# Cross-attention and FP4 feed-forward: q from two products of fp16 pairs, and x's low half ahead of the third h product

## The chip, the cores and the metric

The kernel runs on one core of one Trainium2 chip. The metric is the device time of one execution in microseconds (us); lower is better. Beside it stands the profile of one execution, which says for each engine when each instruction ran, how long, and what it had waited for. The engines are TensorE (PE, with its weight loads as PEld), VectorE (DVE), ScalarE (ACT), GpSimd (POOL) and SyncE (SP), which issues most of the DMAs.

## What is computed

x has 4 x 2048 rows of 512 values, the context 4 x 77 rows of 512. The two halves of the layer are, in the reference's own terms:

```python
x = x + xattn(layernorm(x), ctx, ctx, mask, Wq, bq, Wk, bk, Wv, bv, Wo, bo)
x = x + ffn(layernorm(x), w_gate, w_up, w_down)

# xattn: 16 heads of 32
q = Q @ Wq.T + bq;  k = K @ Wk.T + bk;  v = V @ Wv.T + bv
scores = where(mask, q @ k.T / sqrt(32), -1e9)
o = softmax(scores) @ v @ Wo.T + bo

# ffn: every operand goes through fp4_quant_dequant (blocks of 16, E2M1 grid)
h = silu(fp4(x) @ fp4(w_gate).T) * (fp4(x) @ fp4(w_up).T)      # 1408 wide
y = fp4(h) @ fp4(w_down).T
```

The result must be close to one in float32, so the kernel splits each operand of a product into two 16-bit halves. Where a value is kept as a bf16 high half and a bf16 remainder, three products are summed (high x high, high x low, low x high: `PRODUCTS`, L100). Where both operands are fp16 and the pair is scaled by `SPLIT` = 64 in a certain way, two products are enough (`PAIRS`, L101): the high half holds 63/64 of the value, the low half the rest of it.

## The kernel before

All semaphores, waits and orders are written out by hand. There are 64 tiles of 128 rows. A weight stage (about 76 us) transposes Wk, the context, Wv, Wq, Wo and the quantised w_down on PE, splits each in halves (high on ACT, low on DVE), and makes k and v, which go out to DRAM and come back for each batch. The list `plan` gives the order of these fills; PSUM's 8 banks are taken in turn. Between fills ACT runs twelve scans (`scan`, L1074), which sum the squares of w_down, w_gate and w_up from buffers that SP loads one after the other (`scan_rows`). Their norms give power-of-two scales (`norm_total`, `norm_floor`, `norm_inverse`, `weight_unit`, L1418 to L1447), which ACT waits for (`w_scaled`) ahead of the first w_down fill. A second stage, up to about 200 us, quantises and transposes w_gate and w_up and runs the first tiles between, in an order spelled out for each engine.

Then comes a pipeline, `tiles` (L308), of 60 steps (s = 1 to 60, the middle ones in a loop). A step works on seven tiles at once, a stage of each. The roles are e = s-2 (down product, output), d = s-1 (quantising h), f = s (gate and up products, silu, h), a = s+1 (output projection, second norm, quantising x), b = s+2 (weighted values), n = s+3 (q, scores, softmax) and m = s+4 (first norm). Four tiles of f's work are chunks of 352 columns (`h_chunk`, `silu_chunk`). Each engine goes through its own `step` in its own fixed order, so an instruction that waits holds up all that stands behind it:

- PE (L910): `queries` for n, `clear_scores`, gate/up chunk 0 of f (waits for the transposed x, `xqT_loaded`, and for the last h chunk of the step before, `h_done`), `scores`, projection, down product, gate/up chunk 1, weighted values, chunks 2 and 3.
- ACT (L1224): q high, mask, first norm, codes of h, silu 0 and the 16 exponentials, probabilities of the first pair, second norm, silu 1, codes of x, `probabilities_high(n, 1)`, then `o_high(b)`, `silu_chunk(f, 2)`, `xq_high(a)`, `probabilities_again(n, 1)`, `h_high(d)`, silu 3.
- DVE (L1688): first norm, the scales of h and its division (L1495), q low, maxima, residual, second norm, h chunk 0, rescaling of h, probabilities low, output; then the scales of x (`top(xj)`, L1459, to `divide(xj)`, L1495), h chunk 1, `sums_inverse` and `normalised(b)` (L1628), `snap(xj)` (L1502), `rescale(xj)` (L1506), probabilities low of the second pair, `half_low` of o, h chunk 2, `half_rest` of xq (L1411), `half_rest` of h (L1411, 1408 wide) and h chunk 3.
- SP: among others the transposing DMAs, in the order `xq_transposed(a)`, `o_transposed(b)`, `h_transposed(d)`, probabilities 1.

`queries` (L867) makes q for four groups of heads; each group is one product for the bias and 4 x 3 products of 128 columns.

Of the kernel before, what the change touches and what calls it, by code (L numbers as in the profile page):

```python
# [27 lines left out]
X_GAIN = 256.0  # L28
H_GAIN = 2048.0
# [44 lines left out]
def xattn_fp4_ffn_kernel(nc, x, ctx, mask, wq, bq, wk, bk, wv, bv, wo, bo, w_gate, w_up, w_down, out):  # L74
# [27 lines left out]
    DOWN, GATE_UP = 0, 1  # L102
# [12 lines left out]
    with ExitStack() as es:  # L115
# [21 lines left out]
        wqT = sb("wqT", [P, 2, KC, D], BF16)  # L137
# [7 lines left out]
        ident_b = sb("ident_b", [P, P], BF16)  # L145
        ones_b = sb("ones_b", [3 * QUAD, P], BF16)
# [11 lines left out]
        xnT, qT, oT = (t_room[:, n] for n in range(3))  # L158
        xqT = t_room[:, 3].bitcast(F16)
        xqT_last = xnT.bitcast(F16)  # L160
        halves = sb("halves", [P, 3, 2, D], BF16)
        xn_h, o_h = (halves[:, n] for n in range(2))
# [37 lines left out]
        squares = sb("squares", [P, len(SCANS)])  # L200
        norm_one = sb("norm_one", [P, 2])
        norm_all = sb("norm_all", [P, 2])
        ones_f = sb("ones_f", [P, P])
        half_exp = sb("half_exp", [P, 2])
        w_unit = sb("w_unit", [P, 2])
        w_high, w_full, w_back = (sb(f"w_{n}", [P, 2]) for n in ("high", "full", "back"))
        h_floor = sb("h_floor", [P, 1])
        out_back = sb("out_back", [P, 1])
        norm_ps = q_bank[:, 0:2]
# [5 lines left out]
        for size in (w_size, w_size, c_size, k_size, v_size, w_size):  # L215
# [22 lines left out]
        (consts_done, biases_done, bq_ready, prep_ps, prep_hi, prep_lo,  # L238
         bk_ready, w_val, w_code, w_snap, w_quant, w_ps, w_hi, w_lo) = (sem(n) for n in (
             "consts_done biases_done bq_ready prep_ps prep_hi prep_lo "  # L240
# [43 lines left out]
        fill_scale = [SM_SCALE, 1.0, 1.0, 1.0]  # L284
        raw_sems = [wk_loaded, wv_loaded, wq_loaded, wo_loaded]
# [34 lines left out]
        def _(sp):  # L320
# [47 lines left out]
            sp.wait_ge(prep_lo, KEYS_DONE)  # L368
# [229 lines left out]
        def _(pool):  # L598
# [18 lines left out]
            own.did(pool.tensor_copy(ident_b[:], ident[:]), consts_done, 1)  # L617
# [31 lines left out]
            def norm_inverse(kind):  # L649
                pool.wait_ge(norm_ready, kind + 1)  # L650
                own.did(pool.tensor_tensor(norm_all[:, kind:kind + 1], norm_all[:, kind:kind + 1],
                                           half_exp[:, kind:kind + 1], ALU.pow), norm_root, kind + 1)

            for i in range(KC):
                for half in range(2):
                    weight_end(half, HALF, 2 * i + half + 1,
                               *((prep_ps, fills.index(("down", (i - 1, half + 1))) + 1) if i else ()))

                if i == 0:
                    pool.wait_ge(bias_loaded, 16 * 2)  # L660
                    split_bv()
                    pool.wait_ge(bq_loaded, 16)
                    split_bq()
                    norm_inverse(DOWN)
            norm_inverse(GATE_UP)
# [104 lines left out]
        def _(pe):  # L770
# [10 lines left out]
            def norm_sum(kind):  # L781
                pe.wait_ge(norm_summed, kind + 1)
                pe.matmul(norm_ps[:, kind:kind + 1], ones_f[:], norm_one[:, kind:kind + 1],
                          start=True, stop=True).then_inc(norm_ps_done, 1)

            for n, (kind, what) in enumerate(fills):
                ps = bank[n % 8]
                at_least(pe, prep_lo, n - 7)
                if kind == "weight":
                    which, _, kc = what  # L790
                    if which not in waited:
                        waited.add(which)
                        pe.wait_ge(raw_sems[which], 16)
# [24 lines left out]
                elif kind == "down":  # L818
                    i, m = what
                    if i == 0 and m == 0:  # L820
                        pe.wait_ge(prep_lo, 8)
                        norm_sum(DOWN)
# [13 lines left out]
            norm_sum(GATE_UP)  # L836
# [110 lines left out]
            pe.wait_ge(bq_ready, 1)  # L947
            queries(0, range(GROUPS))
# [104 lines left out]
        def _(act):  # L1053
# [20 lines left out]
            def scan(n):  # L1074
# [3 lines left out]
                else:  # L1078
                    act.wait_ge(scan_loaded[n % 2], 16 * (n // 2))
                at_least(act, scanned, n)  # L1080
                act.activation(scan_out, scan_room[n], ACT.Square,
                               accum_out=squares[:, n:n + 1]).then_inc(scanned, 1)

# [5 lines left out]
            for kind, what in plan:  # L1089
# [33 lines left out]
                if n in scan_after:  # L1123
                    scan(scan_after[n])
                n += 1
# [98 lines left out]
            def step(e, d, f, a, b, n, m):  # L1224
# [176 lines left out]
        def _(dve):  # L1401
# [6 lines left out]

            def rest(dst, whole, high, signal, value):
# [8 lines left out]
            def norm_total(kind, first, last):  # L1418
                dve.wait_ge(scanned, last)
                own.did(dve.tensor_reduce(norm_one[:, kind:kind + 1], squares[:, first:last], AX_X, ALU.add),  # L1420
                        norm_summed, kind + 1)

            def norm_floor(kind):

                dve.wait_ge(norm_ps_done, kind + 1)
                own.did(dve.tensor_scalar(norm_all[:, kind:kind + 1], norm_ps[:, kind:kind + 1], NORM_FLOOR, None,
                                          ALU.max), norm_ready, kind + 1)

            def weight_unit(kind, gain):

                one = slice(kind, kind + 1)
                dve.wait_ge(norm_root, kind + 1)
# [7 lines left out]
                if kind == DOWN:  # L1440
                    own.did(dve.tensor_scalar(w_back[:, one], w_back[:, one], 1.0 / (W_GAIN * gain), None, ALU.mult),
                            w_scaled, kind + 1)
                else:
# [4 lines left out]
                            w_scaled, kind + 1)  # L1448
# [92 lines left out]
            for kind, what in plan:  # L1541
# [4 lines left out]
                if kind == "round":  # L1546
                    if what == 1:
                        norm_total(DOWN, 0, KC)
                    for job in weight_jobs(w_sc, HALF, 2 * what):
                        weight_sum(job, 2 * what)  # L1550
                    if what == 1:
                        norm_floor(DOWN)
                        weight_unit(DOWN, H_GAIN)
# [6 lines left out]
                if kind == "weight":  # L1560
                    which, dst, kc = what
                    own.did(dve.scalar_tensor_tensor(dst[:, LO, kc, :], ps[:], fill_scale[which], dst[:, HI, kc, :],
                                                     ALU.mult, ALU.subtract), prep_lo, n + 1)
# [18 lines left out]
                n += 1  # L1582
            own.restart()
# [104 lines left out]
            def step(e, d, f, a, b, n, m):  # L1688
# [18 lines left out]
                if m is not None:  # L1707
                    half_low(xn_h, xn, xn_hi, xn_lo, m)
# [44 lines left out]
            norm_total(GATE_UP, KC, len(SCANS))  # L1753
            weight_front(0)
            norm_floor(GATE_UP)
# [3 lines left out]
            weight_unit(GATE_UP, X_GAIN)  # L1759
# [3 lines left out]
            half_low(xn_h, xn, xn_hi, xn_lo, 0)  # L1763
# [5 lines left out]
            half_low(xn_h, xn, xn_hi, xn_lo, 1)  # L1769
# [18 lines left out]
            half_low(xn_h, xn, xn_hi, xn_lo, 2)  # L1788
# [31 lines left out]
            half_low(xn_h, xn, xn_hi, xn_lo, 3)  # L1820
# [52 lines left out]
            half_low(xn_h, xn, xn_hi, xn_lo, 4)  # L1873
# [109 lines left out]
```

## Time and profile before

| what | value |
|---|---|
| median of 3 runs (lowest, highest) | 1689.78 us (1688.87, 1690.37) |
| the profiled execution | 1687.9 us, of which the span is 1686.1 us |
| PE busy | 1458.9 us (87%), 15235 instructions |
| PE weight loads | 936.0 us (56%) |
| DVE busy | 1488.0 us (88%), 2436 instructions |
| ACT busy | 1263.8 us (75%), 2415 instructions |
| POOL busy | 393.8 us (23%) |
| chain that ended last | DVE 37%, ACT 33%, issue 18%, DMA 4%, PE 3% |

The chain is followed back from the last instruction, at each step to what released it; "issue" in it is time in which an engine waited for nothing that the profile shows. A busy share is an average over the stages; two engines stand near 90% here and neither share says by itself which of them sets the pace.

### The profile page before, as it was taken

What the parts mean: (1) busy time and instruction counts of PE and PEld (TensorE: products, weight loads), DVE (VectorE), ACT (ScalarE), POOL (GpSimd) and SP (SyncE); (2) the same over time, 40 slices, a digit from 0 to 9 for tenths busy, and PEclk for the clock granted to TensorE, in tenths of its full rate; (3) what the DMA queues carried; (4) which work ended last, traced back from release to release, by engine and by line L of the source; (5) the groups of instructions that cost most, each with busy time, mean ns of one, the idle gap of its engine ahead of it and who ended that gap; (6) DMA issues with size and microseconds to landing.
All of it is one profiled execution on the core that took longest, in us unless ns stands there. A gap on an engine that the chain in (4) does not pass through costs nothing.

```text
span 1686.1 us, 43867 instructions
## 1 busy us (share of the span) xinstructions
PE 1458.9 (87%) x15235; PEld 936.0 (56%) x15300; DVE 1488.0 (88%) x2436; ACT 1263.8 (75%) x2415; POOL 393.8 (23%) x635
## 2 busy tenths in 40 slices
PE   3655799999999999999999999999999999999686
PEld 3343455665556555566555666556665566655443
DVE  5799699999999999999999999999999999999775
ACT  4666677788777887778877788777787777887531
POOL 5232222222222222222222122221212212122120
PEclk7876899999999999999999999999999999999999
DMA  7545687777786777777777767787777777677624
GB/s 250 198 127 121 120 167 167 160 162 176 165 179 160 162 173 172 168 158 160 174 178 172 157 160 167 173 173 156 166 169 177 173 159 161 161 178 163 141 74 95
DMA packets 718018, 272.71 MB, mean 162 GB/s; under 512 B 667578, under 2 KB 669526, under 8 KB 717982
## 3 DMA queue, kind: packets, MB, share of 16 engines
q1 hardware_dynamic: 716814, 272.06, 70.3%
q10 hardware_dynamic: 1168, 0.20, 0.1%
q8 instruction: 19, 0.31, 0.1%
q14 instruction: 17, 0.14, 0.0%
HBM read 73.75 MB, written 34.86 MB: 64 GB/s over the span
## 4 chain that ended last, share of the span: by engine, by line
DVE 37%; ACT 33%; issue 18%; DMA 4%; PE 3%; another core or an unknown queue 1%; DVEq 1%; ACTq 1%; SPq 1%; POOL 0%; POOLq 0%
ACT probs L1147 12%; DVE h_room L1495 7%; DVE h_sc L1459 6%; ACT h_room L1213 5%; ACT p_h L1170 5%; ACT L1147 5%; DVE h_room L1648 4%; ACT silu_g L1141 3%; DVE h_sc L1491 3%; ACT q_room L1205 3%; DVE x_sc L1459 3%; DVE q_room L1628 3%; DVE ln_stats L1612 2%; PE psum L777 2%
## 5 line engine op out<-in xcount | busy, mean ns | idle before, releaser
L851 PE MATMUL psum<-wguT,t_room 128*128 128x352 f16 x4096 | 647.5, 314 | 94.5 <-DMA t_room<-halves 78.5
L851 PEld LDWEIGHTS psum<-wguT,t_room 128*128 128x128 f16 x4096 | 392.5, 98 | 318.5 <-issue 86.7
L777 PE MATMUL psum<-wdT,ph_room 128*128 128x512 f16 x1408 | 317.6, 382 | 8.5 <-DMA ph_room<-h_room 4.3
L1147 ACT ACTIVATE probs<-psum,neg_max 128x77 f32<-128x77 f32 x1024 | 234.8, 350 | 4.9 <-DVE neg_max L1654 4.2
L777 PEld LDWEIGHTS psum<-wdT,ph_room 128*128 128x128 f16 x1408 | 138.3, 98 | 177.4 <-issue 9.4
L686 POOL TENSOR_TENSOR io_room<-io_room,bo_all 128x512 f32<-128x512 f32 x64 | 82.6, 1290 | 595.9 <-DVE h_room L1648 568.7
L777 PE MATMUL psum<-t_room,wqT 128*128 128x128 bf16 x3072 | 198.4, 221 | 0.0
L777 PEld LDWEIGHTS psum<-t_room,wqT 128*128 128x128 bf16 x3072 | 187.8, 99 | 3.0
L777 PE MATMUL psum<-woT,t_room 128*128 128x512 bf16 x704 | 166.5, 386 | 12.2 <-issue 10.1
L1141 ACT ACTIVATE silu_g<-psum,w_back 128x352 f32<-128x352 f32 x256 | 139.7, 546 | 21.6 <-PE psum L851 20.7
L1065 ACT ACTIVATE h_code<-h_room 128x1408 f16<-128x1408 bf16 (+2 forms) x94 | 107.6, 1151 | 62.1 <-DVE h_room L1495 62.1
L1187 ACT ACTIVATE io_room<-io_room,ln_shift,ln_rstd 128x512 f32<-128x512 f32 x64 | 52.2, 815 | 128.7 <-POOL ln_shift L676 128.7
L1648 DVE TENSOR_TENSOR h_room<-psum,silu_g 128x352 f32<-128x352 f32 x256 | 132.9, 519 | 12.8 <-ACT silu_g L1141 12.6
L1411 DVE SCALAR_TENSOR_TENSOR h_room<-h_room 128x1408 f16<-128x1408 f16 x64 | 104.0, 1625 | 26.0 <-ACT h_room L1213 26.0
L676 POOL TENSOR_SCALAR ln_shift<-ln_mean_var,ln_rstd 128x1 f32<-128x1 f32 x128 | 117.6, 919 | 12.6
L777 PEld LDWEIGHTS psum<-woT,t_room 128*128 128x128 bf16 x768 | 71.0, 99 | 85.2 <-issue 6.3
L672 POOL TENSOR_TENSOR ln_var_eps<-ln_mean_var,eps 128x1 f32<-128x1 f32 x128 | 25.0, 196 | 395.7 <-DVE ln_mean_var L1678 338.3
L1406 DVE TENSOR_TENSOR p_h<-probs,p_h 128x624 bf16<-128x624 f32 x128 | 103.9, 812 | 15.2 <-ACT p_h L1164 15.1
L1506 DVE TENSOR_TENSOR h_room<-h_code,h_sc 128x1408 f32<-128x1408 f16 x64 | 104.0, 1625 | 6.8 <-DVE h_code L1502 0.5
L1176 ACT CAST t_room<-psum 128x512 bf16<-128x512 f32 x64 | 37.5, 586 | 89.2 <-PE psum L777 89.2
L1495 DVE SCALAR_TENSOR_TENSOR h_room<-h_room,h_sc 128x1408 f32<-128x1408 f32 x64 | 103.2, 1612 | 0.1
L1459 DVE TENSOR_REDUCE h_sc<-h_room 128x88 f32<-128x1408 f32 x64 | 102.6, 1603 | 0.1
(135 smaller groups left out, 2295.8 us busy)
## 6 DMA issues: line engine op xcount, KB each, us to landing
io_room<-in_x_dram SPq DMA_DIRECT2D x128, 256.0 KB, 2.9
x_scratch<-x_new SPq DMA_DIRECT2D x64, 256.0 KB, 2.1
x_cur<-x_scratch SPq DMA_DIRECT2D x64, 256.0 KB, 2.7
out_dram<-io_room SPq DMA_DIRECT2D x64, 256.0 KB, 2.0
t_room<-halves SPq DMA_TRANSPOSE x192, 3.4
raw<-in_L_ffn_w_down_dram SPq DMA_DIRECT2D x4, 704.0 KB, 6.8
raw<-in_L_ffn_w_gate_dram SPq DMA_DIRECT2D x11, 256.0 KB, 2.6
raw<-in_L_ffn_w_up_dram SPq DMA_DIRECT2D x11, 256.0 KB, 2.9
```

The costliest lines, as they stand in the source:

```text
L676: own.did(pool.tensor_scalar(shift, mean_var[:, 0:1], rstd, -1.0, ALU.mult, ALU.mult), done, value)
L777: ins = pe.matmul(dst, left(i), right(j), start=first and n == 0, stop=last and n == len(terms) - 1)
L851: ins = pe.matmul(ps[:, 0:CW], left[:, i, kc, :], wguT[:, which, j, kc, cols], start=(kc == 0 and i == HI), stop=(kc == KC - 1 and i == LO))
L1065: act.activation(dst, truncated(val), ACT.Copy, scale=CODE_SCALE).then_inc(done, 1)
L1141: act.activation(silu_g[:, c % 2, :], gate_ps[c][:, 0:CW], ACT.Silu, scale=w_back[:, GATE_UP:GATE_UP + 1]).then_inc(silu_done, 1)
L1147: ins = act.activation(probs[:, h, 0:KEYS], score_ps[:, r, g, :], ACT.Exp, bias=neg_max[:, h:h + 1])
L1406: return own.did(dve.tensor_tensor(dst, ps, high, ALU.subtract), signal, value)
L1411: return own.did(dve.scalar_tensor_tensor(dst, high, 1.0 - SPLIT, whole, ALU.mult, ALU.add), signal, value)
L1459: step_of(job, dve.tensor_reduce(job.sc[:, 0, 0:job.nb], blocks(job.src), AX_X, ALU.max, apply_absolute_value=True))
L1495: step_of(job, dve.scalar_tensor_tensor(blocks(job.val), blocks(job.src), job.gain * TIES_DOWN, spread(job.sc, 2, job.nb), ALU.mult, ALU.m ...
L1506: step_of(job, dve.tensor_tensor(blocks(job.res), blocks(job.code), spread(job.sc, row, job.nb), ALU.mult), job.done)
L1648: own.did(dve.tensor_tensor(h[:, c * CW:(c + 1) * CW], up_ps[c][:, 0:CW], silu_g[:, c % 2, :], ALU.mult), h_done, f * CHUNKS + (c + 1))
```

## The change

Wq's halves, `xn_h` and `xnT` become fp16, and `queries` uses `PAIRS`, 4 x 2 products for a group. For that, Wq needs a scale: ACT sums its squares in two halves after scan 3, its norm is worked out together with that of w_down, and ACT multiplies all of the raw Wq by the scale, right after it has waited for `w_scaled`, ahead of the first w_down fill. Wq's transposes now wait for that. The scale is undone in k: DVE multiplies `k_room` (128 x 2464 bf16) by the inverse, and SP's store of k waits for it. The bias row's ones are scaled too. POOL makes an extra 128 x 128 matrix that nothing reads.

In the pipeline, xq's halves move ahead of silu 2 and h chunk 2, and o's halves go behind these; SP's order isn't touched. The diff, cut to its core:

```diff
+Q_GAIN = 32.0
-    DOWN, GATE_UP = 0, 1
+    DOWN, QUERY, GATE_UP = 0, 1, 2
+    EARLY, LATE = slice(DOWN, QUERY + 1), slice(GATE_UP, GATE_UP + 1)
...
-        wqT = sb("wqT", [P, 2, KC, D], BF16)
+        wqT = sb("wqT", [P, 2, KC, D], F16)
...
-        fill_scale = [SM_SCALE, 1.0, 1.0, 1.0]
-        raw_sems = [wk_loaded, wv_loaded, wq_loaded, wo_loaded]
+        fill_scale = [SM_SCALE, 1.0, 1.0 / SPLIT, 1.0]
+        raw_sems = [(wk_loaded, 16), (wv_loaded, 16), (wq_scaled, 1), (wo_loaded, 16)]
...
-            sp.wait_ge(prep_lo, KEYS_DONE)
+            sp.wait_ge(k_scaled, 1)
             sp.dma_start(k_scratch.rearrange("b p w -> p b w"), k_all.rearrange("p b s g k -> p b (s g k)")).then_inc(kv_stored, 16)
...
             def queries(n, groups):
...
                         ins = split_product(q_bank[:, g * P:(g + 1) * P], lambda s: wqT[:, s, kc, g * P:(g + 1) * P],
-                                            lambda s: xnT[:, s, kc, :], False, kc == KC - 1)
+                                            lambda s: xnT[:, s, kc, :], False, kc == KC - 1, PAIRS)
...
+            def scan_queries():
+
+                act.wait_ge(wq_loaded, 16)
+                whole = attn_raw[2].rearrange("p n k -> p (n k)")
+                half = KC * D // 2
+                for part in range(2):
+                    if part:
+                        act.wait_ge(q_scanned, 1)
+                    act.activation(scan_out[:, 0:half], whole[:, part * half:(part + 1) * half], ACT.Square,
+                                   accum_out=squares[:, len(SCANS) + part:len(SCANS) + part + 1]).then_inc(q_scanned, 1)
...
                     if i == 0 and m == 0:
                         act.wait_ge(w_scaled, 1)
+                        act.activation(attn_raw[2], attn_raw[2], ACT.Identity,
+                                       scale=w_full[:, QUERY:QUERY + 1]).then_inc(wq_scaled, 1)
...
             def normed_high(m):
...
-                act.copy(xn_h[:, HI], xn).then_inc(xn_hi, 1)
+                act.activation(xn_h[:, HI], xn, ACT.Copy, scale=Q_GAIN * (SPLIT - 1.0)).then_inc(xn_hi, 1)
...
                 if n is not None:
                     probabilities_high(n, 1)
+                if a is not None:
+                    xq_high(a)
+                if f is not None:
+                    silu_chunk(f, 2)
                 if b is not None:
                     o_high(b)
-                if f is not None:
-                    silu_chunk(f, 2)
-                if a is not None:
-                    xq_high(a)
                 if n is not None:
                     probabilities_again(n, 1)
...
+            def xn_rest(m):
+
+                dve.wait_ge(xn_hi, m + 1)
+                own.did(dve.scalar_tensor_tensor(xn_h[:, LO], xn, Q_GAIN * SPLIT, xn_h[:, HI], ALU.mult, ALU.subtract),
+                        xn_lo, m + 1)
...
                 n += 1
+                if n == KEYS_DONE:
+                    own.after()
+                    own.did(dve.tensor_scalar(k_room, k_room, w_back[:, QUERY:QUERY + 1], None, ALU.mult), k_scaled, 1)
...
                 if m is not None:
-                    half_low(xn_h, xn, xn_hi, xn_lo, m)
+                    xn_rest(m)
...
                 if n is not None:
                     probabilities_low(n, 1)
+                if a is not None:
+                    half_rest(xq_h, xq, xq_hi, xq_lo, a)
+                if f is not None:
+                    h_chunk(f, 2)
                 if b is not None:
                     half_low(o_h, o_sb, o_hi, o_lo, b)
-                if f is not None:
-                    h_chunk(f, 2)
-                if a is not None:
-                    half_rest(xq_h, xq, xq_hi, xq_lo, a)
                 if d is not None:
                     half_rest(h_h, hq, h_hi, h_lo, d)
```

The norm helpers on DVE, POOL and PE now take a slice of kinds, so that the first total covers w_down and Wq; `weight_unit` gets two more one-column instructions there (`q_gain`, and Wq's `w_back`) ahead of `w_scaled`, and one on `ones_b` behind it.

## Rows read from the trace of the kernel before

**Rows 1.** Windows, one step: us, then busy us (instructions) by engine, PEclk, DMA, GB/s
```profile
821.52:844.87 23.35, 21.59 (x237) 13.84 (x236) 21.57 (x35) 18.78 (x36) 5.33 (x9) 1.00 0.77 170
```

**Rows 2.** Waits from 400 to 1400 us: total, times, longest us
```profile
PE psum L851 <- DMA t_room<-halves: 56.5, 43, 1.7
...
DVE h_room L1411 <- ACT h_room L1213: 14.1, 43, 0.3
```

**Rows 3.** Timeline of DVE: the first and the last 1408-wide L1411 of the 60 steps
```profile
213.13 1.62 DVE L1411 SCALAR_TENSOR_TENSOR h_room<-h_room 128x1408 f16<-128x1408 f16 x1 [0.25 <-ACT h_room L1213]
...
1589.87 1.62 DVE L1411 SCALAR_TENSOR_TENSOR h_room<-h_room 128x1408 f16<-128x1408 f16 x1 [0.25 <-ACT h_room L1213]
```

**Rows 4.** Chain that ended last, in order of time, inside one step: start, us, what
```profile
839.03 0.70 DVE q_room L1628
...
839.83 0.05 ACT halves L1201
...
840.84 0.06 ACT halves L1222
...
843.33 0.06 DVE h_room L1411
```

**Rows 5.** Timeline of DVE in the same step: start, us, line, operation, idle before it
```profile
836.38 0.69 DVE L1459 TENSOR_REDUCE x_sc<-q_room 128x32 f32<-128x512 f32 x1 [0.71 <-ACT q_room L1205]
...
839.64 0.28 DVE L1502 TENSOR_SCALAR x_code<-x_code 128x512 uint16<-128x512 uint16 x1
839.96 0.69 DVE L1506 TENSOR_TENSOR q_room<-x_code,x_sc 128x512 f32<-128x512 f16 x1
840.57 0.80 DVE L1406 TENSOR_TENSOR p_h<-probs,p_h 128x624 bf16<-128x624 f32 x1
...
843.33 1.63 DVE L1411 SCALAR_TENSOR_TENSOR h_room<-h_room 128x1408 f16<-128x1408 f16 x1 [0.33 <-ACT h_room L1213]
844.87 0.52 DVE L1648 TENSOR_TENSOR h_room<-psum,silu_g 128x352 f32<-128x352 f32 x1
```

**Rows 6.** Timeline of ACT in the same step
```profile
827.60 1.38 ACT L1065 ACTIVATE h_code<-h_room 128x1408 f16<-128x1408 bf16 x1 [0.51 <-DVE h_room L1495]
...
835.51 0.84 ACT L1205 ACTIVATE q_room<-x_new,ln_shift,ln_rstd 128x512 f32<-128x512 f32 x1
...
838.97 0.69 ACT L1164 CAST p_h<-probs 128x616 bf16<-128x616 f32 x1
839.83 0.62 ACT L1201 CAST halves<-q_room 128x512 bf16<-128x512 f32 x1 [0.17 <-DVE q_room L1628]
...
841.92 1.38 ACT L1213 ACTIVATE h_room<-h_room 128x1408 f16<-128x1408 f32 x1
```

**Rows 7.** Timeline of PE in the same step
```profile
823.34 2.56 PE L851 MATMUL psum<-wguT,t_room 128*128 128x352 f16 x16 [1.32 <-DMA t_room<-halves]
826.18 0.61 PE L892 MATMUL psum<-k_cur,t_room 32*128 32x77 bf16 x48 [0.28 <-DVE t_room L1406]
...
842.04 0.22 PE L871 MATMUL psum<-ones_b,bq_rows 96*128 96x128 bf16 x1
...
842.77 0.22 PE L871 MATMUL psum<-ones_b,bq_rows 96*128 96x128 bf16 x1
```

**Rows 8.** Timeline of ACT in the weight stage
```profile
37.00 1.74 ACT L1116 ACTIVATE wdT<-psum,w_high 128x512 f16<-128x512 f32 x3 [4.57 <-DVE w_back L1441]
...
43.80 0.52 ACT L1106 ACTIVATE wguT<-psum,bk_col 128x308 bf16<-128x308 f32 x1 [0.86 <-PE psum L777]
```

**Rows 9.** Timeline of SP in the weight stage: the store of k and the load behind it
```profile
44.92 0.40 SPq L369 DMA_DIRECT2D k_scratch<-wguT  x1
45.70 0.33 SPq L335 DMA_DIRECT2D h_room<-in_L_ffn_w_up_dram  x1
```

**Rows 10.** Lines with forms apart, 400 to 1400 us: busy us, mean ns, idle us
```profile
L1495 DVE SCALAR_TENSOR_TENSOR h_room<-h_room,h_sc 128x1408 f32<-128x1408 f32 x43 | 69.3, 1612 | 0.0
...
L1406 DVE TENSOR_TENSOR halves<-io_room,halves 128x512 bf16<-128x512 f32 x43 | 29.5, 686 | 0.0
...
L1411 DVE SCALAR_TENSOR_TENSOR halves<-halves,q_room 128x512 f16<-128x512 f16 x42 | 28.6, 681 | 0.0
...
L1502 DVE TENSOR_SCALAR h_code<-h_code 128x1408 uint16<-128x1408 uint16 x43 | 23.3, 543 | 0.0
```

**Rows 11.** Timeline of PE: the same 16 products after a longer and a shorter gap
```profile
201.74 4.11 PE L851 MATMUL psum<-wguT,t_room 128*128 128x352 f16 x16 [5.94 <-DVE h_room L1648]
...
216.46 2.56 PE L851 MATMUL psum<-wguT,t_room 128*128 128x352 f16 x16 [1.86 <-DMA t_room<-halves]
```

More of the change, by code:

```diff
@@ L157, in xattn_fp4_ffn_kernel @@
         t_room = sb("t_room", [P, 4, 2, KC, P], BF16)
-        xnT, qT, oT = (t_room[:, n] for n in range(3))
+        xnT = t_room[:, 0].bitcast(F16)
+        qT, oT = (t_room[:, n] for n in range(1, 3))
         xqT = t_room[:, 3].bitcast(F16)
-        xqT_last = xnT.bitcast(F16)
+        xqT_last = xnT
         halves = sb("halves", [P, 3, 2, D], BF16)
-        xn_h, o_h = (halves[:, n] for n in range(2))
+        xn_h = halves[:, 0].bitcast(F16)
+        o_h = halves[:, 1]
         xq_h = halves[:, 2].bitcast(F16)
@@ L616, in _ @@
             own.after()
-            own.did(pool.tensor_copy(ident_b[:], ident[:]), consts_done, 1)
+            own.did(pool.tensor_copy(ident_b[:], ident[:]))
+            own.did(pool.tensor_tensor(minus_ident[:], zeros_b[:], ident[:], ALU.subtract), consts_done, 1)
             own.restart()
@@ L647, in weight_end, with norm_inverse @@
                                            spread(w_sc[:, half], 3, width // FP4_BLOCK), ALU.mult), w_quant, at)
[L649 to L652, printed above, removed]
+            def norm_inverse(kinds):
+                which = 1 if kinds == EARLY else 2
+                pool.wait_ge(norm_ready, which)
+                own.did(pool.tensor_tensor(norm_all[:, kinds], norm_all[:, kinds], half_exp[:, kinds], ALU.pow),
+                        norm_root, which)
             for i in range(KC):
@@ L663, in _ @@
                     split_bq()
[L664 to L665 removed]
+                    norm_inverse(EARLY)
+            norm_inverse(LATE)
             own.restart()
@@ L792, in _ @@
                         waited.add(which)
-                        pe.wait_ge(raw_sems[which], 16)
+                        pe.wait_ge(*raw_sems[which])
                     for r in range(KC):
@@ L1418, in norm_total, with early_total, late_total, norm_floor @@
             def norm_total(kind, first, last):
[L1419 to L1432, printed above, removed]
+                return own.did(dve.tensor_reduce(norm_one[:, kind:kind + 1], squares[:, first:last], AX_X, ALU.add))
+            def early_total():
+                dve.wait_ge(scanned, KC)
+                norm_total(DOWN, 0, KC)
+                dve.wait_ge(q_scanned, 2)
+                norm_total(QUERY, len(SCANS), len(SCANS) + 2)
+                own.after()
+                dve.sem_inc(norm_summed, 1)
+            def late_total():
+                dve.wait_ge(scanned, len(SCANS))
+                norm_total(GATE_UP, KC, len(SCANS))
+                own.after()
+                dve.sem_inc(norm_summed, 1)
+            def norm_floor(kinds):
+                which = 1 if kinds == EARLY else 2
+                dve.wait_ge(norm_ps_done, which)
+                own.did(dve.tensor_scalar(norm_all[:, kinds], norm_ps[:, kinds], NORM_FLOOR, None, ALU.max),
+                        norm_ready, which)
+            def weight_unit(one, gain):
+                which = 1 if one == EARLY else 2
+                dve.wait_ge(norm_root, which)
                 own.did(dve.tensor_scalar(w_unit[:, one].bitcast(U32), norm_all[:, one].bitcast(U32), EXPONENT, None,
@@ L1439, in weight_unit @@
                 own.after()
-                if kind == DOWN:
-                    own.did(dve.tensor_scalar(w_back[:, one], w_back[:, one], 1.0 / (W_GAIN * gain), None, ALU.mult),
-                            w_scaled, kind + 1)
+                if which == 1:
+                    down, query = slice(DOWN, DOWN + 1), slice(QUERY, QUERY + 1)
+                    own.did(dve.tensor_scalar(q_gain[:], w_unit[:, query], W_GAIN * SPLIT * Q_GAIN, None, ALU.mult))
+                    own.did(dve.tensor_scalar(w_back[:, query], w_back[:, query], 1.0 / (W_GAIN * SPLIT * Q_GAIN), None,
+                                              ALU.mult))
+                    own.did(dve.tensor_scalar(w_back[:, down], w_back[:, down], 1.0 / (W_GAIN * gain), None, ALU.mult),
+                            w_scaled, 1)
+                    own.after()
+                    dve.wait_ge(consts_done, 1)
+                    own.did(dve.tensor_scalar(ones_b[:], ones_b[:], q_gain[0:3 * QUAD], None, ALU.mult), ones_ready, 1)
                 else:
@@ L1561, in _ @@
                     which, dst, kc = what
-                    own.did(dve.scalar_tensor_tensor(dst[:, LO, kc, :], ps[:], fill_scale[which], dst[:, HI, kc, :],
-                                                     ALU.mult, ALU.subtract), prep_lo, n + 1)
+                    if which == 2:
+                        rest(dst[:, LO, kc, :], ps[:], dst[:, HI, kc, :], prep_lo, n + 1)
+                    else:
+                        own.did(dve.scalar_tensor_tensor(dst[:, LO, kc, :], ps[:], fill_scale[which], dst[:, HI, kc, :],
+                                                         ALU.mult, ALU.subtract), prep_lo, n + 1)
                 elif kind == "ctx":
@@ L1582, in _ @@
                 n += 1
+                if n == KEYS_DONE:
+                    own.after()
+                    own.did(dve.tensor_scalar(k_room, k_room, w_back[:, QUERY:QUERY + 1], None, ALU.mult), k_scaled, 1)
             own.restart()
```

61 lines of the change are left out of this document (34 added, 27 removed).

## The prediction

> **What bounds the kernel now.** I looked first at how often a step of the pipeline comes round. The 1408-wide L1411 runs once in each of the 60 steps, and from the first to the last of them 1376.74 us pass [rows 3]: 59 spacings of 23.33 us, more than four fifths of the time. So what a step takes is the question. In one step of 23.35 us PE is busy 21.59 us and DVE 21.57 us [rows 1]. Either could be the bound, and the busy shares don't decide it.
>
> The waits look at first as if they spoke for PE: its largest is for the transposed x, 56.5 us over 43 steps or 1.3 us a step, while DVE's wait for L1213 is only 0.33 us a step [rows 2]. But a wait on an engine costs only if that engine's work is what the next step waits for. So I followed the chain inside one step, and it never touches PE. It goes DVE, ACT, DVE, ACT, and each handoff takes place at once:
>
> - A: from DVE's L1411 on h (819.98, which is 843.33 less one step of 23.35) over h chunk 3 and the scales and division of h to ACT's codes of h at 827.60, for which ACT had been idle [rows 5, 6]: 7.62 us.
> - B: ACT from there over silu 0, the exponentials and the second norm (835.51 for 0.84) to DVE's L1459 on x at 836.38, for which DVE had been idle 0.71 us [rows 5, 6]: 8.78 us.
> - C: DVE from there over x's division and h chunk 1 to the end of `normalised` (L1628) at 839.73, and ACT's `o_high` at 839.83 [rows 4, 6]: 3.45 us. ACT had been idle for it.
> - D: ACT's `o_high`, silu 2, `xq_high`, `probabilities_again` and `h_high` back to back, the last at 841.92 for 1.38, to DVE's L1411 on h at 843.33, for which DVE was idle 0.33 us [rows 5, 6]: 3.50 us.
>
> The sum is 23.35 us, the whole step. That is a closed loop, and it sets the pace. DVE's idle time and ACT's are both parts of it. PE is paced by it: it waits 1.32 us for x and 0.28 us for q's low half [rows 7].
>
> **The reordering.** The change touches the border of C and D. ACT takes the five instructions of D in the order `xq_high`, silu 2, `o_high`, `probabilities_again`, `h_high`. They are the same five, so D still takes 3.50 us. But its first now waits for another thing. `o_high` needed L1628, which ends at 839.73. `xq_high` needs `rescale(xj)` (L1506), which DVE does two instructions later: it begins at 839.96 and takes 0.69, so it ends at 840.65 [rows 4, 5]. With the same 0.10 us of handoff `xq_high` starts at 840.76. ACT is free long before (L1164 starts at 838.97 and takes 0.69 [rows 6]), and silu 2, which could have filled the gap, stands behind `xq_high`. So C grows from 3.45 to 4.38 us, and the loop from 23.35 to **24.28 us, 0.93 us more a step**.
>
> I walked DVE through the rest: probabilities low starts at 840.57 as before [rows 5] and ends with `xq_high` at about 841.4; then x's low half, h chunk 2 at 842.0, o's low half at 842.5 to 843.1, and then it waits for `h_high`, which ends at 841.92 + 0.93 + 1.38 = 844.23. DVE's idle time before L1411 on h becomes about 1.1 us in place of 0.33. No other wait is later than that one.
>
> The price over the pipeline is 59 x 0.93 = **+54.9 us**. Handoffs between DVE and ACT in these rows lie between 0.03 and 0.10 us, and records of neighbours overlap by 0.1, so I bound the 0.93 by 0.80 and 1.10: +47 to +65 us. The sixtieth step's delay is within that.
>
> **The products of q.** A group of q takes 842.77 - 842.04 = 0.73 us for 13 products [rows 7], 56 ns each. Sixteen fewer in a step are 0.90 us less of PE. x's low half is done 1.1 us earlier as well. Both come to PE ahead of gate/up chunk 0, which is where it waits. What is late next there is `h_done`: the chunk overwrites the bank that h chunk 3 reads, and that ends 844.87 + 0.52 - 843.33 = 2.06 us behind L1411's start [rows 5], against 3.36 us (823.34 - 819.98) at which chunk 0 starts now [rows 7]. So chunk 0 starts 1.2 us earlier against DVE and the scores behind it wait 1.5 us for q's low half in place of 0.28, since DVE does that at the same place of A as before. From the scores on PE stands where it stood. The gain is taken up whole by these two waits: **0 us**. If the loop were not the bound, it would be worth up to 0.90 us a step.
>
> The first norm's halves cost the same in the new form: the fp16 form of three operands takes 681 ns, the bf16 subtraction 686 [rows 10]. 0 us.
>
> **The weight stage.** Three things are new on a path. (1) ACT scales the raw Wq, 2048 wide, ahead of the first w_down fill at 37.00 [rows 8]; at 1.38 us for 1408 columns [rows 6] that is 2.0 us, with 0.2 to 0.3 us more for the small instructions of the norms ahead of it. ACT had 0.86 us of slack before keys fill 3 at 43.80 [rows 8], so that fill is late by 1.4 us and starts at 45.2. (2) DVE then scales k, 2464 wide. The trace has no such instruction; the 16-bit L1502 takes 0.543 us for 1408 columns, the 32-bit L1495 1.612 [rows 10], so it is between 0.95 and 2.8 us, and I take 0.95, as both its operand and result are 16-bit in SBUF, as L1502's are. (3) SP's store of k waits for that, and behind it in SP's queue stands the load for scan 8, which went out at 45.70, 0.78 us behind the store at 44.92 [rows 9]. The store went out 1.12 us behind that fill's start; so it now goes at 45.2 + 1.12 + 0.95 = 47.3, and the load after the store's 0.40 at 47.7: +2.0 us, or +3.9 us with the dear form of (2). The loads for the scans follow one another from there to the end of the stage, so all of it is late by this. The two scans of Wq cover themselves, as ACT is idle 4.57 us ahead of 37.00 [rows 8]; without that cover they would be about 2 us. Shorter q products in the second stage may give back up to 2 us, where DVE and loads mostly set the order; I take 0. POOL's extra matrix is made before the first weights land. Sum: **+2.0 us**, between 0 and +3.9.
>
> **The sum.** 1687.9 + 54.9 + 2.0 = 1744.8 us against the profiled execution. The median of the runs stands 1.9 us above that execution, so I predict **1747 us**, 3.4% slower.
>
> **The rivals.**
>
> *PE is the bound (faster).* If x's transpose were what holds the step, it would shrink by what PE loses: 0.90 us, so 59 x 0.90 = 53 us less, with the weight stage 1689.8 - 53 + 2.0 = 1639 us. For it speaks the 1.3 us wait; against it that A to D close to the step without PE, and that DVE alone needs 21.57 us. Even a loop without any ACT wait at `h_high` saves only 0.33 us a step, 1672 us. Chance 0.05.
>
> *The delay is absorbed (same).* ACT idles 4.6 us in a step. If `h_high` were not the last to arrive, the step would stay at 23.35 and only the weight stage would show: 1689.8 + 2.0 = 1692 us. It would need 0.9 us of slack behind `h_high`, and DVE's wait of 0.33 us for it in every step says that there is none. Chance 0.03.
>
> *TensorE's clock falls (much slower).* PE's gap ahead of chunk 0 becomes about 2.0 us, and 1.5 us ahead of the scores. [...] Chance 0.05. [...]
>
> *The change doesn't do what it says.* The products do go from 12 to 8 a group by the code, and the moved lines are in all 60 steps; this I count within the others.
>
> **How the numbers follow.** The forecast has 0.87: its own bounds are 1689.8 + 47 + 0 = 1737 and 1689.8 + 65 + 3.9 = 1759. The range should also hold handoffs that I have not seen, so I take 1732 to 1761. Rivals outside it hold 0.13. A measurement of this kernel tells some 0.2% (3.4 us) from no change. Faster by more than that 0.05, within it 0.03, slower 0.92.
>
> **What would show it.** The spacing of L1411 on h should be 24.28 us; DVE's idle time before it 1.1 us, released by ACT's L1213; ACT should wait some 1.1 us for L1506 ahead of `xq_high`; PE's wait ahead of chunk 0 should be about 2 us and name h chunk 3, not the DMA; the scores should wait 1.5 us; scan 8's load should go out near 47.7 us. I am wrong if the spacing stays at 23.35 or falls, which would mean that the loop isn't one, or if PEclk in the pipeline leaves 1.00.

## The result and the profile after

The changed kernel takes 1744.95 us in the median of 4 runs (1744.39 to 1747.14), against 1689.74 us before: a ratio of 1.033, 95% interval 1.0312 to 1.0347. It is slower by 3.3%, where 1747 us were predicted. The execution in the profile took 1747.14 us with a span of 1745.4 us, 59.3 us more than the span of before.

The engines' totals, first part of the page of the kernel after:

```profile
PE 1444.3 (83%) x14276; PEld 892.6 (51%) x14276; DVE 1494.9 (86%) x2441; ACT 1262.4 (72%) x2420; POOL 395.2 (23%) x636
```

TensorE runs nearly a thousand instructions fewer and is busy 14.6 us less; ACT does as much as before, DVE 6.9 us more. Most of the time went into idleness. Line numbers moved: L1411 is now L1443, L1213 is L1239, L1222 is L1248, L1506 is L1558, L1648 is L1706. What answers to [rows 3], the timeline of DVE at the first and the last wide L1443 of the 60 steps:

```profile
218.38 1.63 DVE L1443 SCALAR_TENSOR_TENSOR h_room<-h_room 128x1408 f16<-128x1408 f16 x1 [1.11 <-ACT h_room L1239]
...
1649.83 1.62 DVE L1443 SCALAR_TENSOR_TENSOR h_room<-h_room 128x1408 f16<-128x1408 f16 x1 [1.11 <-ACT h_room L1239]
```

That is (1649.83 - 218.38) / 59 = 24.26 us a step, against 23.33. The 59.3 us of the span divide so: the first L1443 on h comes 5.25 us later, the 59 spacings take 1431.45 us in place of 1376.74, which is +54.7, and what lies behind the last is 0.7 us shorter (95.6 against 96.2 us).

Inside a step, first the timeline of ACT of the kernel after, which answers to [rows 6]:

```profile
868.30 0.69 ACT L1190 CAST p_h<-probs 128x616 bf16<-128x616 f32 x1
870.10 0.63 ACT L1248 ACTIVATE halves<-q_room 128x512 f16<-128x512 f32 x1 [1.10 <-DVE q_room L1558]
...
872.18 1.38 ACT L1239 ACTIVATE h_room<-h_room 128x1408 f16<-128x1408 f32 x1
```

and DVE's of the same step, which answers to [rows 5]:

```profile
865.72 0.69 DVE L1511 TENSOR_REDUCE x_sc<-q_room 128x32 f32<-128x512 f32 x1 [0.71 <-ACT q_room L1231]
...
868.37 0.69 DVE L1686 TENSOR_TENSOR q_room<-psum,inv_sum 128x512 f32<-128x512 f32 x1
...
869.29 0.69 DVE L1558 TENSOR_TENSOR q_room<-x_code,x_sc 128x512 f32<-128x512 f16 x1
...
873.59 1.62 DVE L1443 SCALAR_TENSOR_TENSOR h_room<-h_room 128x1408 f16<-128x1408 f16 x1 [1.11 <-ACT h_room L1239]
```

ACT is free at 868.99 and now waits 1.10 us for x's rescaling, which ends at 869.98; before, it waited 0.17 us for o. Stretch C is 870.10 - 865.72 = 4.38 us, D is 873.59 - 870.10 = 3.49 us, both as worked out. DVE pays for it with an idle time of 1.11 us ahead of h's low half, 0.33 before.

TensorE's timeline of the kernel after shows something else that had been given only a small chance. Chunk 0 and the scores in successive steps:

```profile
608.71 3.95 PE L858 MATMUL psum<-wguT,t_room 128*128 128x352 f16 x16 [1.90 <-DVE h_room L1706]
612.79 0.74 PE L899 MATMUL psum<-k_cur,t_room 32*128 32x77 bf16 x48
632.98 2.56 PE L858 MATMUL psum<-wguT,t_room 128*128 128x352 f16 x16 [1.77 <-DVE h_room L1706]
637.07 0.61 PE L899 MATMUL psum<-k_cur,t_room 32*128 32x77 bf16 x48 [1.52 <-DVE t_room L1432]
657.25 4.24 PE L858 MATMUL psum<-wguT,t_room 128*128 128x352 f16 x16 [1.89 <-DVE h_room L1706]
661.43 0.60 PE L899 MATMUL psum<-k_cur,t_room 32*128 32x77 bf16 x48
681.52 2.56 PE L858 MATMUL psum<-wguT,t_room 128*128 128x352 f16 x16 [1.80 <-DVE h_room L1706]
```

The wait ahead of chunk 0 is for h chunk 3 and no more for the DMA, and the scores wait 1.52 us, both as predicted. But in some steps the same 16 products take about 4 us in place of 2.56. Windows on the first of these chunks give the granted clock, the third number from the end of each line:

```profile
608.71:609.65 0.94, 0.94 (x7) 0.63 (x8) 0.94 (x2) 0.00 (x0) 0.82 (x1) 1.00 0.06 15
609.75:612.66 2.91, 2.91 (x11) 1.18 (x8) 2.84 (x7) 0.50 (x1) 1.70 (x5) 0.50 1.06 240
```

So the granted clock fell from 1.00 to 0.50 one microsecond into the products, behind the gap of 1.9 us and not in it. This happened to 14 of the 59 chunks 0 of the pipeline, behind gaps of 1.8 to 2.3 us, and to none before; most gaps of 1.9 us left the clock at 1.00. Here it costs nothing: the scores behind it had 1.52 us to spare, and those steps are as long as the others, 24.28 us at most.

### The profile page after: what moved, and what is told of

Its sections match the earlier page's. It is cut to its first block, busy times and chain, and to the rows that moved or that the text cites. A ratio compares the mean times of both kernels' runs of the same rounds, so it can differ in the third digit from the quotient of the medians.

```text
span 1745.4 us, 41900 instructions
## 1 busy us (share of the span) xinstructions
PE 1444.3 (83%) x14276; PEld 892.6 (51%) x14276; DVE 1494.9 (86%) x2441; ACT 1262.4 (72%) x2420; POOL 395.2 (23%) x636
## 4 chain that ended last, share of the span: by engine, by line
DVE 39%; ACT 32%; issue 17%; DMA 4%; PE 3%; ACTq 1%; another core or an unknown queue 1%; DVEq 1%; SPq 1%; POOL 0%; POOLq 0%
ACT probs L1173 11%; DVE h_room L1547 7%; DVE h_sc L1511 5%; ACT h_room L1239 5%; ACT L1173 4%; DVE h_room L1706 4%; ACT silu_g L1167 4%; DVE h_sc L1543 3%; DVE q_room L1558 2%; ACT q_room L1231 2%; DVE x_sc L1511 2%; DVE q_room L1686 2%; ACT p_h L1196 2%; DVE ln_stats L1670 2%; ACT halves L1227 2%
## 5 line engine op out<-in xcount | busy, mean ns | idle before, releaser
L858 PE MATMUL psum<-wguT,t_room 128*128 128x352 f16 x4096 | 671.3, 322 | 128.0 <-DVE h_room L1706 124.5
L858 PEld LDWEIGHTS psum<-wguT,t_room 128*128 128x128 f16 x4096 | 400.7, 100 | 365.7 <-DVE h_room L1706 134.3
L1213 ACT ACTIVATE io_room<-io_room,ln_shift,ln_rstd 128x512 f32<-128x512 f32 x64 | 52.1, 815 | 218.4 <-POOL ln_shift L684 218.4
L785 PE MATMUL psum<-woT,t_room 128*128 128x512 bf16 x768 | 183.4, 390 | 2.2 <-DMA t_room<-halves 2.2
L1443 DVE SCALAR_TENSOR_TENSOR h_room<-h_room 128x1408 f16<-128x1408 f16 x64 | 104.0, 1625 | 71.5 <-ACT h_room L1239 71.5
L1167 ACT ACTIVATE silu_g<-psum,w_back 128x352 f32<-128x352 f32 x256 | 139.0, 543 | 24.0 <-PE psum L858 23.3
L1706 DVE TENSOR_TENSOR h_room<-psum,silu_g 128x352 f32<-128x352 f32 x256 | 132.7, 519 | 15.0 <-ACT silu_g L1167 14.9
L785 PE MATMUL psum<-t_room,wqT 128*128 128x128 f16 x2048 | 141.4, 222 | 0.0
L785 PEld LDWEIGHTS psum<-t_room,wqT 128*128 128x128 f16 x2048 | 130.6, 100 | 3.0
L1558 DVE TENSOR_TENSOR h_room<-h_code,h_sc 128x1408 f32<-128x1408 f16 x64 | 104.0, 1625 | 6.5
L899 PE MATMUL psum<-k_cur,t_room 32*128 32x77 bf16 x3072 | 41.2, 200 | 71.3 <-DVE t_room L1432 67.8
```

The costliest lines, as they stand in the source:

```text
L785: ins = pe.matmul(dst, left(i), right(j), start=first and n == 0, stop=last and n == len(terms) - 1)
L858: ins = pe.matmul(ps[:, 0:CW], left[:, i, kc, :], wguT[:, which, j, kc, cols], start=(kc == 0 and i == HI), stop=(kc == KC - 1 and i == LO))
L1167: act.activation(silu_g[:, c % 2, :], gate_ps[c][:, 0:CW], ACT.Silu, scale=w_back[:, GATE_UP:GATE_UP + 1]).then_inc(silu_done, 1)
L1443: return own.did(dve.scalar_tensor_tensor(dst, high, 1.0 - SPLIT, whole, ALU.mult, ALU.add), signal, value)
L1558: step_of(job, dve.tensor_tensor(blocks(job.res), blocks(job.code), spread(job.sc, row, job.nb), ALU.mult), job.done)
L1706: own.did(dve.tensor_tensor(h[:, c * CW:(c + 1) * CW], up_ps[c][:, 0:CW], silu_g[:, c % 2, :], ALU.mult), h_done, f * CHUNKS + (c + 1))
```

## The experiments

The theory: the reordering alone makes the loop DVE, ACT, DVE, ACT 0.93 us longer. The rivals: the products or the clock are the cause; TensorE is the bound. Each kernel was timed beside the kernel before on its own chip; ratios are to that.

**e1: the products without the reordering.** Both engines get their old order back:

```diff
                 if n is not None:
                     probabilities_high(n, 1)
-                if a is not None:
-                    xq_high(a)
+                if b is not None:
+                    o_high(b)
                 if f is not None:
                     silu_chunk(f, 2)
-                if b is not None:
-                    o_high(b)
+                if a is not None:
+                    xq_high(a)
```

and the same on DVE with `half_rest` of xq and `half_low` of o.

> The changed kernel with the old order of the four moved instructions in ScalarE's and VectorE's steps; the eight products of a q group, Wq's scale and k's scale stay. Loop theory (the 0.93 us a step come from the reordering alone): L1443 on h comes every 23.33 us again, 59 x 0.93 = 55 us come back, 1744.9 - 55 = about 1690 to 1694 us; TensorE waits about 2.2 us a step for x. Rival, the products or TensorE's clock are the cause: the spacing stays near 24.27 us and the time above 1730 us. Rival, TensorE is the bound and the reordering only hid it: with 0.90 us less work a step the time falls to about 1640 us.

It took 1706.99 us, ratio 1.0116 (1.0099 to 1.0133): 38 us come back, not 55. The spacing says why: 36 of 59 are 23.3 us as the theory has it, and 23 are some 0.8 us longer, 18 us in all. TensorE and DVE in one of the longer steps and the next, timelines of e1:

```profile
431.67 3.74 PE L858 MATMUL psum<-wguT,t_room 128*128 128x352 f16 x16 [2.22 <-DMA t_room<-halves]
435.34 0.97 PE L899 MATMUL psum<-k_cur,t_room 32*128 32x77 bf16 x48
...
455.44 2.56 PE L858 MATMUL psum<-wguT,t_room 128*128 128x352 f16 x16 [1.44 <-DMA t_room<-halves]
458.56 0.61 PE L899 MATMUL psum<-k_cur,t_room 32*128 32x77 bf16 x48 [0.56 <-DVE t_room L1432]
```

```profile
428.28 1.63 DVE L1443 SCALAR_TENSOR_TENSOR h_room<-h_room 128x1408 f16<-128x1408 f16 x1 [0.33 <-ACT h_room L1239]
439.23 0.69 DVE L1728 TENSOR_TENSOR x_new<-psum,io_room 128x512 f32<-128x512 f32 x1 [1.28 <-PE psum L785]
...
452.36 1.62 DVE L1443 SCALAR_TENSOR_TENSOR h_room<-h_room 128x1408 f16<-128x1408 f16 x1 [0.58 <-ACT h_room L1239]
```

With 0.90 us less of q, TensorE waits 2.22 us for x's transpose instead of 1.32. Behind such a gap the granted clock falls in some steps (here from 1.00 to 0.50, 1.2 us into chunk 0), chunk 0 takes 3.74 us and the scores 0.97, and now there is no slack in front of the scores to hide it: DVE waits 1.28 us for the projection ahead of the residual. So eight products in place of twelve make this order slower, by way of the clock. The rival that the clock matters was right here in part; that TensorE is the bound was wrong by 67 us.

**e8: e1 with the gap filled.** The cause was still an inference from rows, so the gap was closed with idle work:

```diff
+                    for extra in range(7):
+                        pe.matmul(head_ps[extra % 4][:, 0:GROUPS * KEYS], zeros_b[:],
+                                  zeros_b[:, 0:1].to_broadcast([P, GROUPS * KEYS]), start=True, stop=True)
                     clear_scores()
```

> e1_old_order with seven idle products of 308 columns (0.13 us each, zeros into banks that are cleared right behind) put ahead of the clearing products, so that TensorE's gap ahead of chunk 0 goes from 2.2 to about 1.3 us. The computation is unchanged. Theory (in e1 the clock fell in that gap in about 23 of 59 steps, and each of them was 0.8 us longer): the granted clock stays at 1.00 in the pipeline, every step is 23.33 us, 1707 - 17 = 1690 us, although TensorE has more work. Rival, the longer steps of e1 come from something else (the transposes, the order): 1707 us or more.

1691.81 us, ratio 1.002 (1.001 to 1.0031). TensorE in a step of e8, its timeline:

```profile
428.67 2.56 PE L858 MATMUL psum<-wguT,t_room 128*128 128x352 f16 x16 [1.23 <-DMA t_room<-halves]
431.56 0.61 PE L899 MATMUL psum<-k_cur,t_room 32*128 32x77 bf16 x48 [0.34 <-DVE t_room L1435]
```

No chunk 0 of the 59 is slow, no spacing is longer, and the mean is 23.33 us. Seven idle products a step won back 15 us, and the granted clock from 400 to 1400 us is 1.00 where e1 has 0.97. That settles that the gap, by the clock, is what e1 paid for in its loop. The 3 to 4 us that are left against before are near the 2.3 us by which the first wide L1443 (215.43 us, 213.13 before) comes late.

**e2: the reordering without the products.** The kernel before with the four instructions moved as in the change.

> The kernel before with the reordering alone; twelve products, bf16, no scales. Loop theory: 24.27 us a step, as TensorE has room for its 0.90 us more in the waits of 1.8 and 1.5 us, and without the 4.3 us that the changed kernel loses ahead of the pipeline: 1744.9 - 4.3 = 1741 us. Rival, the products or the clock: 1690 us, as before. Rival, TensorE is the bound: x comes to it 1.1 us earlier, so below 1690 us.

1742.76 us, ratio 1.0324 (1.0306 to 1.0341), spacing 24.25 us. The reordering alone is worth all of the loss: 1742.76 - 1687.8 = 55.0 us against 54.9 worked out. Its DVE timeline has the same wait as the changed kernel:

```profile
868.79 1.62 DVE L1411 SCALAR_TENSOR_TENSOR h_room<-h_room 128x1408 f16<-128x1408 f16 x1 [1.11 <-ACT h_room L1213]
```

The two parts are not additive. The products' part of the change costs 1706.99 - 1687.8 = 19 us in the old order (e1). In the new, where the scores' slack hides the clock, it is 1744.95 - 1742.76 = 2 us at most: the kernel before, beside which each of the two was timed, differs by 1.9 us as well, and the ratios 1.033 and 1.0324 can't be told apart.

**e3 and e4: one engine at a time.** e3 is the changed kernel with the old order on ACT alone, e4 with the old order on DVE alone.

```diff
e3, ACT's step:
-                    xq_high(a), silu_chunk(f, 2), o_high(b)
+                    o_high(b), silu_chunk(f, 2), xq_high(a)
e4, DVE's step:
-                    half_rest(xq_h, ...), h_chunk(f, 2), half_low(o_h, ...)
+                    half_low(o_h, ...), h_chunk(f, 2), half_rest(xq_h, ...)
```

> The changed kernel with ScalarE in the old order and VectorE in the new. Loop theory: only ScalarE's order makes the loop longer, since its first instruction of that stretch then waits for the normalised o and not for x's rescaling. VectorE's x low half waits a little for xq_high, 23.33 us a step, 1690 to 1694 us. If VectorE's order were the cause: 24.27 us a step.

> The changed kernel with ScalarE in the new order and VectorE in the old. Loop theory: 24.27 us a step, about 1745 us, though x's low half now waits behind o's and reaches TensorE 2 us later than in the changed kernel: the scores have 1.5 us of slack and chunk 0 waits for h chunk 3 anyway. If VectorE's order were the cause: 23.33 us a step, 1692 us.

e3 took 1688.05 us in one run, the kernel before 1687.8 beside it; its spacing is 23.35 us. So ACT's order is the whole cause, and DVE's move of x alone is free. Where DVE is moved and ACT isn't, x reaches TensorE earlier: the gap ahead of chunk 0 is mostly 1.3 us and 1.1 us are left ahead of the scores, so the clock trouble of e1 is gone too (granted clock 1.00 from 400 to 1400 us; one of 59 spacings is longer).

e4 took 1771.32 us in one run, 26 us above its expectation. The 24.28 us steps are there, but 27 of 59 are more than 0.4 us longer, up to 25.9, and the mean is 24.68. Timeline of TensorE in e4, two steps:

```profile
665.80 2.56 PE L858 MATMUL psum<-wguT,t_room 128*128 128x352 f16 x16 [2.57 <-DMA t_room<-halves]
668.48 0.61 PE L899 MATMUL psum<-k_cur,t_room 32*128 32x77 bf16 x48
690.06 4.87 PE L858 MATMUL psum<-wguT,t_room 128*128 128x352 f16 x16 [3.29 <-DMA t_room<-halves]
694.87 0.85 PE L899 MATMUL psum<-k_cur,t_room 32*128 32x77 bf16 x48
```

x's low half comes last there, the gap grows to 3.3 us, and the scores' slack is used up. In the second of these steps the granted clock is 0.50 all through chunk 0, from 690.06 to 694.9 us. Steps with a gap of 3.3 us in which the clock stays at 1.00 still take 24.28 us. The expectation had counted on that slack and on a full clock.

**e10: DVE's new order on the kernel before.** Twelve products, no scales.

> The kernel before with VectorE's new order alone (x's low half first), ScalarE's order old, twelve products. Loop theory: 23.35 us a step, the same as before: VectorE waits a little for xq_high and x comes to TensorE 0.6 us earlier, where nothing of the loop waits. 1688 us, within 0.2% of before; with e3 this says that the eight products are worth nothing in this loop. Rival, TensorE's wait for x still counts for something: below 1680 us.

1687.44 us, ratio 0.999 (0.998 to 1.0), spacing 23.32 us. With e3 at 23.35 us the four fewer products of a group are worth nothing in this loop, in either direction, once the gap is short.

**e9: the scaling left out.** e3 without these, and without the waits for them:

```diff
-                        act.activation(attn_raw[2], attn_raw[2], ACT.Identity,
-                                       scale=w_full[:, QUERY:QUERY + 1]).then_inc(wq_scaled, 1)
...
-                    own.did(dve.tensor_scalar(k_room, k_room, w_back[:, QUERY:QUERY + 1], None, ALU.mult), k_scaled, 1)
```

> e3 (the changed kernel with ScalarE's old order) without ScalarE's scaling of Wq and without VectorE's scaling of k, whose waits go too; these two parts of the computation are left out, the squares of Wq stay. Prediction's working: these two hold the load for scan 8 back, so it goes out at about 45.8 instead of 47.9 us and all behind it comes 2.0 to 2.6 us earlier: about 1686 us against 1688 for e3. Rival: the pipeline's start is set by the second stage and its clock, and these 2 us are taken up there: 1688 us.

1688.38 us, ratio 0.9994 (0.9982 to 1.0006): not told apart from e3, nor from before. The load for scan 8, which went out at 47.63 us in e3, goes at 46.88 here, only 0.8 us earlier, in the timeline of SP of e9:

```profile
46.10 0.40 SPq L375 DMA_DIRECT2D k_scratch<-wguT  x1
46.88 0.33 SPq L341 DMA_DIRECT2D h_room<-in_L_ffn_w_up_dram  x1
```

But the two traces are not alike just there. The 48 products of k, which the store of k needs, in PE's timeline of e3 and of e9:

```profile
37.00 6.90 PE L785 MATMUL psum<-wguT 128*128 128x308 bf16 x48
36.90 8.05 PE L785 MATMUL psum<-wguT 128*128 128x308 bf16 x48
```

From 37 to 45 us the granted clock is 0.94 in e3 and 0.80 in e9. Before, the same products take 6.82 us, and the 1.2 us more of e9 match the 1.2 us by which its load is later than that of before (45.70). So at this load nothing speaks against the prediction's path. By the end of the weight stage, though, e9 is no earlier than the changed kernel (its first division of the second stage starts at 80.59 us, against 80.68), and its time is that of e3. What the two scalings cost in the end stays open.

**e5, e6 and e7: the loop made shorter.** If the loop sets the pace, taking instructions out of it must pay where cutting TensorE's work did not. ACT's two `probabilities_again` stand in stretches B and D, and nothing in the same step needs them. e5 is e3 with the first one moved, e6 has both, and in both SP's transpose of pair 0 goes to the end:

```diff
ACT's step:
                     exponentials_second(n, range(2, GROUPS))
-                    probabilities_again(n, 0)
...
-                    probabilities_again(n, 1)        (e6)
                 if d is not None:
                     h_high(d)
+                    probabilities_again(n, 1)        (e6)
                 if f is not None:
                     silu_chunk(f, 3)
+                    probabilities_again(n, 0)
SP's step:
-                    probabilities(n, 0)
                 if a is not None:
                     xq_transposed(a)
...
                     probabilities(n, 1)
+                    probabilities(n, 0)
```

> e3 with probabilities_again(n, 0) moved behind silu 3, so that ScalarE reaches the second norm 0.59 us earlier, and SyncE's transpose of that pair behind those of h and of the other pair. Loop theory: this instruction stands in stretch B of the loop and nothing in the step needs it, so the step falls by up to 0.59 us, to 22.76 us, and the time to 1688 - 59 x 0.59 = 1653 us. Rival, TensorE or the transposes set the pace as well: the step stays above 23.2 us, 1680 us or more.

> e5 with probabilities_again(n, 1) moved behind h_high, so that it leaves stretch D. D is then 0.59 us shorter on ScalarE, but VectorE's own instructions between the normalised o and L1443 on h take 3.4 us, so only about 0.2 us more is won: 22.5 us a step, about 1641 us. Rival as for e5.

e5: 1663.93 us in one run, spacing 22.86 us. It saves 0.49 us a step and not 0.59, since DVE now reaches the scales of x without idle time. e6: 1650.61 us, ratio 0.9776 (0.9759 to 0.9792), spacing 22.63 us. Both are 10 us above what was expected: the steps are 0.1 us longer, and from the last step's low half of h to the end e5 and e6 need 97.8 and 95.4 us, where e3 needs 92.7. In e6's DVE timeline two waits of the loop are gone, the one ahead of the scales of x (0.71 us before) and the one ahead of h's low half:

```profile
827.45 1.62 DVE L1444 SCALAR_TENSOR_TENSOR h_room<-h_room 128x1408 f16<-128x1408 f16 x1
...
843.23 0.69 DVE L1512 TENSOR_REDUCE x_sc<-q_room 128x32 f32<-128x512 f32 x1
```

e7 asks whether the shorter loop makes the products worth their scales: the kernel before, twelve products, with DVE's order and both moves of e6.

> The kernel before (twelve products, bf16, no scales) with VectorE's new order and both moves of e6. If TensorE's 0.90 us a step matter once the loop is shorter, it is slower than e6 by up to 0.5 us a step (TensorE's 21.6 us busy and its waits then nearly fill 22.5 us): 1641 to 1670 us. If they still don't, it is faster than e6 by the 3 to 4 us that the scales cost ahead of the pipeline: 1638 us.

1648.19 us, ratio 0.9755 (0.9736 to 0.9774), spacing 22.62 us: the same step as e6. By its median this is the fastest kernel of the study, though its interval overlaps e6's. It has none of the products' part of the change. From 400 to 1200 us of e6 and of e7, windows:

```profile
400.00:1200.00 800.00, 736.97 (x7713) 457.03 (x7714) 763.03 (x1203) 666.56 (x1267) 189.24 (x320) 1.00 0.77 173
```

```profile
400.00:1200.00 800.00, 769.16 (x8274) 488.50 (x8273) 762.95 (x1201) 668.34 (x1278) 189.39 (x319) 1.00 0.77 173
```

DVE is busy 95% of the time in both, and TensorE with twelve products 96%. TensorE's extra work still fits; the third product of each three is free there.

## Why the prediction held, point by point

- **The loop and its border.** A to D were right, and so was the price: 0.93 us a step worked out, 24.26 - 23.33 = 0.93 measured, 54.7 us against 54.9. e2 shows it alone, e3 and e4 that it is ACT's order. DVE's idle time of 1.1 us (1.11), ACT's of 1.1 us (1.10), TensorE's waits of 2 and 1.5 us (1.77 to 1.90, and 1.52) came as named.
- **The products at 0 us.** Right for the two changes together within 2 us, but the reason was incomplete, and the sentence that they would be worth up to 0.90 us if the loop were not the bound missed the other sign. The working saw the gap ahead of chunk 0 and took the full clock for granted. In the old order the same change of the products costs 19 us (e1), 15 of which filling the gap brings back (e8).
- **The clock.** The prediction gave 0.05 to a fall of the clock. In [rows 11] the 16 products take 2.56 us behind a gap of 1.86 us, at a granted clock of 1.00, and 4.11 us behind one of 5.94 us, at 0.61 on average, and the gap that was worked out, about 2.0 us, is near the shorter one. The clock fell in 14 of 59 steps, behind gaps of 1.8 to 2.3 us. So the working failed here, and by the prediction's own sign: PEclk is 0.98 from 400 to 1400 us, where it was to stay at 1.00. The forecast stood only because the scores' 1.5 us of slack, worked out under another heading, took it; as the slack had not been set against the clock, that is luck. The whole difference of those two rows, 1.55 us, in each step would have been too high a price even where the slack is gone: e1's slow steps are 0.8 us longer and only 23 of 59; three steps of e4, with the granted clock at 0.50 through the whole chunk, are 1.6 us longer. One row tells little about the next gap of its length: in e1 the clock fell behind gaps of 2.2 us in 23 of 59 steps and not each time, and in e8, with the wait filled, in none.
- **The weight stage.** The load for scan 8 was put at 47.7 us and went out at 47.93, ACT's scaling took the 2.00 us put down, and k's 0.86 us where 0.95 was put down. Two misses offset each other on the way: the store of k went out at 46.86 where 47.3 was worked out, and the load 1.07 us behind it, where 0.40 was put down although [rows 9] has 0.78. But the pipeline started 5.25 us later, of which 0.93 is step 1's own delay; the 4.3 us left are twice the term of +2.0. About 2.6 us were there by the end of the weight stage (DVE's first division of the second stage is at 80.68 us, 78.04 before). The rest came in the second stage, where 0 was put down: the projection of tile 0 takes 5.30 us in place of 4.26, at a granted clock of 0.50 in place of 0.59. But this isn't fixed: with the same code there e1 takes 4.26 us for it, at 0.64, and starts the pipeline at 215.12 us, 2.0 us later than before. Why the clock differs from one execution to the next stays open.
- **The end.** Assumed unchanged, it was 0.7 us shorter.

That the number came out so near is in part luck. For the profiled execution 1744.8 us was worked out and it took 1747.14, 2.3 us more. To get the median the prediction added 1.9 us, but here the median, 1744.95 us, stands 2.2 us below the profiled execution. The two misses have opposite signs.

## What to carry to other kernels

Look for the loop that closes over several engines: handoffs without slack whose stretches add up to the spacing of the steps. An order that hands one engine its data earlier is paid on the engine whose next instruction now waits for a later result, so for each moved instruction ask what its first wait was, and what it is now. Taking work off an engine that wasn't in the loop gained nothing here, and on TensorE it could lose: behind the longer gap its granted clock fell from 1.00 to 0.50 in some steps (23 of 59 in e1), so see first what slack stands behind the gap; instructions of the loop that nobody in the step needs are where the gain was.

## What the runs showed of the hardware

- TensorE's granted clock fell from 1.00 to 0.50 at gaps of mostly 1.9 us (the changed kernel, 14 of 59 steps) and 2.2 us (e1, 23 of 59), and not in other steps with the same gap. In the changed kernel it fell mostly 0.2 to 1.0 us after the products behind the gap had begun. With the gaps of mostly 1.2 to 1.4 us of e8 and of the kernel before it did not fall in any of the steps.
- Idle products in such a gap were cheaper than the gap: e8 spends 1.0 us a step on its seven (426.10 to 427.12 us in one) and is 15 us faster than e1.
- A scaling in place of 128 x 2464 bf16 elements took 0.86 us on VectorE, and one of 128 x 2048 in 32 bits 2.00 us on ScalarE.
